# Moving the scaling pass of an activation quantizer from the vector engine to the scalar engine

### What is the reference?

```python
def _act_quant(x):
    scale = 127.0 / jnp.clip(jnp.max(jnp.abs(x), axis=-1, keepdims=True), 1e-05)
    xq = jnp.clip(jnp.round(x * scale), -128.0, 127.0) / scale
    return x + jax.lax.stop_gradient(xq - x)
...
def _bitlinear(x, w):
    return jnp.einsum('bsi,oi->bso', _act_quant(x), _weight_quant(w))
...
gate = jax.nn.silu(_bitlinear(x, w_gate))     # x: 4 x 4096 x 1024, w_gate: 4096 x 1024
up = _bitlinear(x, w_up)
return _bitlinear(gate * up, w_down)          # w_down: 1024 x 4096
...
x = _layernorm(x + _L0_attn_ref(x, ...), axis=-1)
x = _layernorm(x + _L0_ffn_ref(x, ...), axis=-1)
```

### Which lines change?

The first of the two passes over each 512 columns of `hbuf`, multiply by the row's scale and add `MAGIC`, is done by ScalarE as an activation with scale and bias, and not by VectorE. It waits for all that VectorE has been given so far, and VectorE's second pass waits for it. `MAGIC` now comes from a 128x1 tile that GpSimd fills once at the start.

```diff
+        magicc = sb("magicc", [128, 1], F32)
...
+                    _gchain(lambda e: e.memset(magicc[:], MAGIC))
...
                                 for i4 in range(4):
                                     c8 = 8 * i4
                                     hs = i4 * INNER + b8 * 512
-                                    P.emit(v, lambda e, hs=hs, c8=c8: e.tensor_scalar(
-                                        hbuf[:, hs:hs + 512], hbuf[:, hs:hs + 512],
-                                        xsc[:, c8 + 6:c8 + 7], MAGIC,
-                                        ALU.mult, ALU.add))
+                                    mk_o1 = P.emit(s, lambda e, hs=hs, c8=c8:
+                                                   e.activation(
+                                                       hbuf[:, hs:hs + 512],
+                                                       hbuf[:, hs:hs + 512],
+                                                       AF.Identity,
+                                                       bias=magicc[:, 0:1],
+                                                       scale=xsc[:, c8 + 6:c8 + 7]),
+                                                   waits=[(cV, cV.v)],
+                                                   incs=[(cA, 1)])
                                     mk_hq = P.emit(v, lambda e, i4=i4, hs=hs:
                                                    e.tensor_scalar(
                                                        hq[:, i4 * 512:i4 * 512 + 512],
...
                                                        MAGIC, 127.0,
                                                        ALU.subtract, ALU.min),
                                                    waits=([mk_tr4[i4]]
-                                                          if mk_tr4[i4] else []),
+                                                          if mk_tr4[i4] else [])
+                                                   + [(cA, mk_o1[1])],
                                                    incs=[(cV, 1)])
```

### Where does the old version spend its time?

One profiled execution on the slowest core, in us unless ns is written; L12 is line 12 of the kernel. 1 busy time (PEld: TensorE's weight loads), 2 busy tenths in 40 slices (PEclk: granted clock), 3 DMA queues, 4 the chain that ended last, 5 costly groups with the idle time before them and its releaser, 6 DMA issues.

```text
span 3617.0 us, 32078 instructions; the slowest of 8 cores (3595.7 to 3617.0 us)
## 1 busy us (share of the span) xinstructions
PE 1722.0 (48%) x8721; PEld 592.5 (16%) x8824; DVE 1416.4 (39%) x2757; ACT 1013.5 (28%) x1228; POOL 18.7 (1%) x54
## 2 busy tenths in 40 slices
PE   1211112222004443447577577746863962963874
PEld 0000000000001110111111111112321431431331
DVE  1453464444445555332311311134524434443453
ACT  1300301221000001537487488831211120220120
POOL 1000000000000000000000000000000000000000
PEclk9955555555556555555555555557996985986897
DMA  6345344222340000010100100014233322412422
GB/s 122 141 171 176 139 174 146 75 68 59 120 149 12 12 0 12 1 47 1 47 1 1 41 7 1 1 41 143 88 96 100 120 75 96 156 50 74 158 77 82
DMA packets 144052, 278.40 MB, mean 77 GB/s; under 512 B 11016, under 2 KB 109576, under 8 KB 137736
## 3 DMA queue, kind: packets, MB, share of 16 engines
q1 hardware_dynamic: 109304, 192.97, 16.0%
q10 hardware_dynamic: 25344, 67.12, 5.4%
q0 software_dynamic: 9232, 16.25, 2.9%
HBM read 250.61 MB, written 41.94 MB: 81 GB/s over the span
## 4 chain that ended last, share of the span: by engine, by line
PE 21%; ACT 16%; DVE 11%; DMA 5%; issue 5%; DVEq 1%; ACTq 0%; SPq 0%
PE ps_f L1085 6%; PE ps_f L1096 6%; PE ps_f L1212 5%; ACT PTb L734 4%; ACT PTb L738 4%; ACT PT L734 3%; ACT PT L738 3%; DMA wdbuf<-scr_d 2%; ACT hqT L30 2%; DVE den_sb L812 1%; DMA xo_t<-xo 1%; PE ps_sc L710 1%; DMA x1f<-scr_x 1%; PE ps_den L765 1%; PE ps_pv L781 1%
## 5 line engine op out<-in xcount | busy, mean ns | idle before, releaser
L710 PE MATMUL ps_sc<-qn,khat 32*128 32x512 bf16 (+3 forms) x1280 | 312.9, 530 | 135.1 <-ACT PT L734 48.6
L1085 PE MATMUL ps_f<-wgbuf,xqT 128*128 128x512 bf16 x996 | 245.2, 386 | 103.4 <-DMA wgbuf<-scr_g 67.8
L1212 PE MATMUL ps_f<-wdbuf,hqT 128*128 128x512 bf16 x1000 | 248.6, 400 | 80.9 <-ACT hqT L30 34.5
L1096 PE MATMUL ps_f<-wubuf,xqT 128*128 128x512 bf16 x1008 | 243.0, 382 | 1.6 <-DMA wubuf<-scr_u 0.7
L746 DVE TENSOR_TENSOR PT<-PT,maskD 128x512 bf16<-128x512 bf16 x64 | 27.2, 425 | 489.0 <-ACT PT L738 489.0
L1110 DVE SCALAR_TENSOR_TENSOR hbuf<-ps_f,xsc,gate_s 128x512 f32<-128x512 f32 x128 | 96.0, 750 | 255.7 <-ACT gate_s L1104 255.7
L734 ACT ACTIVATE PT<-ps_sc,negMb 128x1024 bf16<-128x1024 f32 (+3 forms) x160 | 157.6, 985 | 121.3 <-PE ps_sc L710 108.8
L1104 ACT ACTIVATE gate_s<-ps_f,xsc 128x512 f32<-128x512 f32 x128 | 87.9, 687 | 345.6 <-PE ps_f L1096 345.5
L357 PE MATMUL ps_tr<-ident,xst 128*128 128x128 bf16 x384 | 52.2, 304 | 266.4 <-DVE xTc L29 176.9
L290 ACT ACTIVATE wqbuf_s<-wfbuf 128x1024 bf16<-128x1024 f32 (+1 forms) x48 | 91.7, 1910 | 287.6 <-DVE absacc L294 131.3
L734 ACT ACTIVATE PTb<-ps_sc,negMb 128x1024 bf16<-128x1024 f32 (+3 forms) x160 | 157.6, 985 | 36.1 <-PE ps_sc L710 24.6
(11 more groups left out here) (222 smaller groups left out, 2386.9 us busy)
## 6 DMA issues: line engine op xcount, KB each, us to landing
wgbuf<-scr_g SPq DMA_DIRECT2D x64, 512.0 KB, 4.6
wubuf<-scr_u SPq DMA_DIRECT2D x64, 512.0 KB, 7.0
wfbuf<-wgT SPq DMA_DIRECT2D x8, 2048.0 KB, 9.9
wfbuf<-wgT ACTq DMA_DIRECT2D x8, 2048.0 KB, 8.1
wfbuf<-wuT SPq DMA_DIRECT2D x8, 2048.0 KB, 12.4
wfbuf<-wuT ACTq DMA_DIRECT2D x8, 2048.0 KB, 9.4
wfbuf<-wdT SPq DMA_DIRECT2D x32, 512.0 KB, 3.7
wfbuf<-wdT ACTq DMA_DIRECT2D x32, 512.0 KB, 3.3
```

Source lines behind the costliest of these rows:

```text
L710: e.matmul(ps_sc[:, j * 512 + stc:j * 512 + 512], khat[32 * j:32 * j + 32, gi * T + sc * 128: gi * T + sc * 128 + 128], qn[32 * j:32 * j + 32,
L1085: P.emit(t, lambda e, c=c, i4=i4, bi=bi, gb=gb: e.matmul(ps_f[:, gb:gb + 512], xqT[:, i4 * D + c * 128:i4 * D + c * 128 + 128], wgbuf[bi][ ...
L1096: P.emit(t, lambda e, c=c, i4=i4, bi=bi, ub=ub: e.matmul(ps_f[:, ub:ub + 512], xqT[:, i4 * D + c * 128:i4 * D + c * 128 + 128], wubuf[bi][ ...
L1212: e.matmul(ps_f[:, ((2 + i4) % 4) * 512: ((2 + i4) % 4) * 512 + 512], hqT[:, i4 * INNER + io * 128: i4 * INNER + io * 128 + 128], wdbuf[bi ...
```

### How fast was the old version?

| what | value |
|---|---|
| time, median of 2 runs | 3640.37 us (3618.78 to 3661.95) |
| profiled execution, its own time | 3618.6 us |
| its span, slowest core (core 2) | 3617.0 us |
| spans of the 8 cores | 3595.7 to 3617.0 us |
| PE busy in the span | 1722.0 us (48%) |
| DVE busy | 1416.4 us (39%) |
| ACT busy | 1013.5 us (28%) |
| chain that ended last, by engine | PE 21%, ACT 16%, DVE 11%, DMA 5%, issue 5% |

### Faster or slower?

The kernel now needs 8.1% more time.

| what | before | after |
|---|---|---|
| time, median | 3620.14 us (10 runs, 3612.43 to 3669.24) | 3910.5 us (11 runs, 3901.58 to 3930.45) |
| ratio, 95% interval | | 1.0807 (1.0791 to 1.0824) |
| span of the profiled execution, slowest core | 3617.0 us | 3911.6 us |
| ACT busy in it | 1013.5 us | 1120.4 us |
| DVE busy in it | 1416.4 us | 1354.7 us |

The change costs 290 us. (Two of the ten times before, 3661.95 and 3669.24 us, lie over 1% above the other eight; the median hardly depends on them.) It took 61.7 us of busy time off VectorE and gave 106.9 us to ScalarE, so the sum of the two engines' work doesn't come near the loss.

What follows compares the result with a forecast made beforehand. It took ACT's in-order queue to serialise three of four pieces per block in the down projection's first half. About 190 us of steps plus 75 us of low clock led to 3875 us, range 3790 to 3945 us.

Steps and rivals of the forecast that it cites:

- The rival: First half of the down projection: ACT's passes run under the matmuls, DVE's shorter chunk start shows; 3610 us; within 2%: 0.04.
- VectorE's relief: Down projection's first half: 128 passes of 0.49 us leave DVE, nearly none of them on the path.
- The serial steps: Copy, scaling, rounding, next copy for three pieces per block: 2.7 us instead of 0.67, about 190 us in all.
- The clock's term: Each block's 16 matmuls after TensorE's rest: 5.97 us at clock 0.54, not 3.61; 75 us more, about 110 at most.
- most blocks turned: Most of the 32 blocks get the low clock after TensorE's rest: 32 x 2.3 = 75 us more.

### Why was the prediction right?

The forecast was 3875 us, in a range of 3790 to 3945, with a chance of 0.95 for slower by over 2%. The time is 3910.5 us, 8.1% over before.

**The main cause: three of every four scaling passes stand in ScalarE's in-order queue behind a copy that can't start until the matmuls of the previous block have ended.** The prediction said so, and it is shown. With the same four passes on ScalarE, but emitted ahead of the copies, the kernel took 3615.75 us, 1.0002 times the time before (0.9991 to 1.0013); with the scaling on VectorE as before, and only made to wait for the last copy, it took 3859.06 us against 3614.22. Order alone removes the loss, and a wait alone makes most of it (that kernel has one run). The Trainium skill, page "TensorE: Matmul & The Clock Gate", section "Architectural detail: the array is 16× 32×32, not 1× 128×128", calls the queues of ScalarE and VectorE strict FIFO. The trace agrees: ScalarE rested 4.18 us under a block's matmuls, while the inputs of the next scaling had been there for 3.6 us.

**The rival was a stage in which ScalarE has slack, with a time of 3610 us.** The slack was real: ScalarE was idle 4.13 us in each block of 6.73 before, and the reordered kernel put 3.53 us of scaling there. The change as made couldn't reach it, since a copy stood in front. The judgment that the queue's order decides over the free time held.

**VectorE's relief gained nothing that shows.** The prediction put nearly none of the 128 x 0.49 us on the path. The reordered kernel has VectorE relieved in the same way (1355.0 us busy, from 1416.4) and runs as fast as before, within 0.13%; small effects of the relief and of the added work on ScalarE could offset each other within that.

**The serial steps were a little under-sized.** The forecast was 2.7 us for a step (2.8 in the first blocks) and about 190 us in all. A step is the time from one of a block's four copies to the next. At the full clock it measured 2.88 us, from 0.67 in the 28 steady blocks and 1.12 in the first ones: 28 x 3 x (2.88 - 0.67) + 4 x 3 x (2.88 - 1.12) = 207 us. The kernel with filler matmuls, which has these steps and nearly no low clock (0.97 over this stage of the first chunk), measured 206 us over before. The short term is the scaling pass itself. It was taken as 0.63 us, from a logarithm over 4 partitions of 512 columns, with neither a bias tile nor a scale tile; the scaling has both, and takes 0.816 us. Over the 96 passes on the path that is 18 us. The Trainium skill, "ScalarE: Activation LUTs", section "What ACT_TABLE_LOAD costs", gives 186 ns plus 0.833 ns for each column, and about 93 ns more for each [128,1] pointer operand. An estimate from that page is 613 ns without and 799 ns with two of them; the measured 0.628 and 0.816 us agree within 3%, difference included.

**The clock's term was right in kind, and near in size partly by luck.** The prediction had 75 us if most blocks turned, from 32 blocks of 16 matmuls that are 2.3 us slower, and up to 110 us, for which it gives no working. Between the matmuls TensorE now waits three times 2.5 us with four short transposes each, the granted clock of the stage fell from 0.91 to 0.64, and the 16 matmuls of a block took 4.9 to 6.6 us where they took 3.61. They start at the lower of the two levels, 1.2 GHz, and the clock rises to 2.4 GHz on the way: in the block looked at, it was 0.51 over the first 2.75 us of the matmuls and 1.00 over the last 1.70. The Trainium skill's page "TensorE: Matmul & The Clock Gate" (Part 1) names the same two levels and says that a hardware monitor sets them by how busy the array has lately been. The trace agrees: filler matmuls alone, in TensorE's waits, brought the clock of a block to 1.00, its 16 matmuls to 3.61 us and the ratio to before from 1.0807 to 1.0571. About 85 us, three tenths of the loss, is the clock.

The size hides two errors that nearly offset each other. Against the reordered kernel, which has the same work, TensorE was busy 66 us longer with the matmuls of the down projection (316.0 against 249.7 us) and 19 us longer with the transposes (66.7 against 47.9): 85 us again. The matmuls' part is below 75 us, since the first block of each chunk had slow matmuls already (5.97 us before), and only 28 blocks could turn: 28 x 2.36 = 66 us. The transposes' part, 0.2 us for each batch of four, the prediction left out.

The split of the loss into 206 us of steps and 85 us of clock comes from one kernel between two others, so that the two add up says nothing. What bears it out is that each is found a second time, the steps as 207 us from the timelines and the clock as 85 us from TensorE's busy time. The prediction's own terms don't quite add up to its forecast: 190 and 75 us on top of the profiled 3618.6 us are 3884 us, and it says 3875 without a reason. From 3884 us to the measured 3910.5 it is about 17 us in the steps and 10 in the clock.

### What carries over to other kernels?

Before an operation moves to an idler engine, look at which instruction will stand ahead of it in that engine's queue and what that one waits for; idle time behind a blocked instruction can't be used. If the operation prepares the next block, emit it before the instructions that wait for this one: here that difference was about 290 us (ratios of 1.0807 and 1.0002) with the same work on the same engines. And where new waits fall between groups of matmuls, add the matmuls' own slowdown to the waits; here it was three tenths of the loss.

### What did the runs show that was not expected?

Useless work made the kernel faster: 768 extra matmuls of 512 columns took 190.7 us of TensorE's time and shortened the whole by about 85 us (ratio 1.0807 to 1.0571). With 1.89 us of fillers in each wait of 2.5 us the 16 matmuls took 3.61 us, and TensorE still rested 0.77 us before the next transposes. No other amount was tried.

A scalar engine pass over 128x512 f32 cost 0.816 us with bias and scale both read from tiles, 0.19 us more than the nearest pass without them (0.628 us, a logarithm over 4x512). VectorE did the same arithmetic in 0.486 us.

The reordered kernel works by a small margin: the four scalings end 0.14 us before the copies of the block begin, and 0.09 us of that is the gap that stands between any two operations of ScalarE there. By this estimate little more than 0.05 us could be added before ScalarE delays the copies; this was not tried.
